# Attention scores in three PSUM banks with overlapping wide tiles, turned probabilities in three

## What was changed

Scores use banks 0 to 2 instead of 0 to 3. Each row tile has a fixed place: rows 0 and 3 bank 2, row 1 bank 0, row 2 bank 1, rows 4, 6 and 7 banks 0-1, row 5 banks 1-2. `SHARED_WITH[i]` says how many rows back the last one lies that used one of these banks; TensorE waits for its exponential. Rows 3, 4 and 5 move one slot earlier. Bank 3 becomes a third bank for turned chunks. Two banks for FFN statistics move with it.

```diff
-SCORE_SLOT = [1, 2, 3, 5, 6, 8, 9, 11]
+SCORE_SLOT = [1, 2, 3, 4, 5, 7, 9, 11]
+SCORE_BANK = [2, 0, 1, 2, 0, 1, 0, 0]
+SHARED_WITH = [3, 2, 3, 3, 2, 1, 1, 1]
...
-        s_ps = [bank(0, 2), bank(2, 2)]
-        pT_ps = [bank(4), bank(5)]
+        s_ps = [bank(0, 2), bank(1, 2), bank(2)]
+        pT_ps = [bank(4), bank(5), bank(3)]
...
         def stat_ps(f):
-            return bank(2 + f) if f < 2 else bank(4 + f % 2)
+            return bank(f) if f < 2 else bank(4 + f % 2)
...
# TensorE, scores(g, i)
-                if n >= 2:
-                    pe.wait_ge(exp_done, n - 1)
+                if n >= SHARED_WITH[i]:
+                    pe.wait_ge(exp_done, n - SHARED_WITH[i] + 1)
...
-                    ins = three(pe, s_ps[n % 2][:, c:end], q[par][:, 0, rows_], q[par][:, 1, rows_],
+                    ins = three(pe, s_ps[SCORE_BANK[i]][:, c:end], q[par][:, 0, rows_], q[par][:, 1, rows_],
...
# TensorE, turn_probs(c)
-                if c >= 2:
-                    pe.wait_ge(pT_lo_done, c - 1)
+                if c >= 3:
+                    pe.wait_ge(pT_lo_done, c - 2)
...
-                    ins = pe.transpose(pT_ps[c % 2][:, o:o + P], probs[:, col:col + P], ident[:])
+                    ins = pe.transpose(pT_ps[c % 3][:, o:o + P], probs[:, col:col + P], ident[:])
...
```

More of the change, by code:

```diff
@@ L997, in exps @@
                     act.wait_ge(inv_done, NT * (g - 1))
-                act.activation(probs[:, p_column(i):p_column(i + 1)], s_ps[n % 2][:, 0:width], ACT.Exp,
+                act.activation(probs[:, p_column(i):p_column(i + 1)], s_ps[SCORE_BANK[i]][:, 0:width], ACT.Exp,
                                bias=neg_max[:, par, i:i + 1], scale=-1.0, accum_out=row_sum[:, par, i:i + 1]).then_inc(exp_done, 1)
@@ L1006, in turned_high @@
                     act.wait_ge(pv_done, c - TURNED + 1)
-                act.activation(pT_hi[:, c % TURNED, c0:], pT_ps[c % 2][:, c0:], ACT.Copy).then_inc(pT_hi_done, 1)
+                act.activation(pT_hi[:, c % TURNED, c0:], pT_ps[c % 3][:, c0:], ACT.Copy).then_inc(pT_hi_done, 1)
             def attended_high(c):
@@ L1310, in maxima @@
                     dve.wait_ge(mask_in, 16)
-                s = s_ps[n % 2][:, 0:(i + 1) * P]
+                s = s_ps[SCORE_BANK[i]][:, 0:(i + 1) * P]
                 dve.tensor_tensor_reduce(out=s, in0=s, in1=mask[:, (NT - 1 - i) * P:], scale=-1.0, scalar=-3.0 * MASKED, op0=ALU.add,
@@ L1331, in turned_low @@
                     dve.wait_ge(k_lo_made, 2)
-                dve.tensor_tensor(pT_lo[:, c % TURNED, c0:], pT_ps[c % 2][:, c0:], pT_hi[:, c % TURNED, c0:].bitcast(F32),
+                dve.tensor_tensor(pT_lo[:, c % TURNED, c0:], pT_ps[c % 3][:, c0:], pT_hi[:, c % TURNED, c0:].bitcast(F32),
                                   ALU.subtract).then_inc(pT_lo_done, 1)
```

## The computation

```python
h = _layernorm(x, axis=-1) * (1 + ca) + sa
# attention, for every batch and head
s = jnp.einsum('bhik,bhjk->bhij', q, k)        # q, k rotated and scaled
s = s - 1e+30 * mask                           # causal
p = jax.nn.softmax(s, axis=-1)
o = jnp.einsum('bhij,bhjv->bihv', p, v)
x = x + ga * (o.reshape(b, t, NH * DH) @ wo)
# FFN
h = _layernorm(x, axis=-1) * (1 + cb) + sb
x = x + gb * (relu(h @ W1 + b1) @ W2 + b2)
```

## The kernel as it stood

| | |
|---|---|
| median of 3 runs | 2726.89 us (2723.95 to 2728.72) |
| profiled execution | 2728.03 us, its span 2726.2 us |
| TensorE busy, whole span | 2627.7 us (96%) |
| VectorE, ScalarE, GpSimd busy, whole span | 61%, 45%, 45% |
| TensorE share of the chain that ended last | 85% |
| 900 to 1000 us (attention): TensorE busy | 99.80 of 100 us |
| same: VectorE, ScalarE, GpSimd busy | 77.61, 65.91, 70.01 of 100 us |
| same: granted TensorE clock | 1.00 of full speed |
| first and last transpose of probabilities begin | 603.8 and 1346.2 us |

### Profiler output for the unedited kernel

The page is one execution under the profiler, slowest core; times in us unless marked ns, Lnnn a source line. Parts: engine busy times, 40 slices in busy tenths (PEclk is TensorE's granted clock), DMA queues, the critical chain, the costliest instruction groups (busy, mean ns, idle before and its releaser), DMA issues.

```text
span 2726.2 us, 34526 instructions
## 1 busy us (share of the span) xinstructions
PE 2627.7 (96%) x12424; PEld 2172.3 (80%) x12424; DVE 1669.5 (61%) x2842; ACT 1237.5 (45%) x2251; POOL 1229.4 (45%) x802
## 2 busy tenths in 40 slices
PE   3999999998999999999889999999999899999999
PEld 1787888877888888888777888888887688888887
DVE  4454555438777777777655545444534866677676
ACT  2333333347666666666443333333333444444443
POOL 2333334448777777777455545454534220011110
PEclk7999999999999999999899999999999999999999
DMA  5987888843333333333256546554575677777775
GB/s 179 224 189 147 179 186 184 172 131 90 110 114 114 116 113 116 117 114 103 90 199 221 189 162 223 203 202 164 203 248 207 207 276 252 238 249 245 257 254 173
DMA packets 260970, 488.08 MB, mean 179 GB/s; under 512 B 45744, under 2 KB 82864, under 8 KB 260800
## 3 DMA queue, kind: packets, MB, share of 16 engines
q1 hardware_dynamic: 260800, 485.89, 58.2%
HBM read 284.35 MB, written 201.46 MB: 178 GB/s over the span
## 4 chain that ended last, share of the span: by engine, by line
PE 85%; DVE 5%; DMA 3%; ACT 2%; issue 2%; POOL 2%; SPq 1%; ACTq 0%; DVEq 0%; POOLq 0%
PE banks L334 27%; PE banks L336 26%; PE banks L335 26%; PE banks L773 4%; ACT probs L998 1%; DVE x_res L1350 1%; DVE pT_lo L1332 1%; DMA x1T<-x_res 1%; PE banks L696 1%; POOL w_s L1660 0%; POOL w L1660 0%; DMA ln_stats<-mean_rstd 0%; DMA qk_rows<-qk_stage 0%; DMA operand<-a_operands 0%; DVE x_out L1473 0%
## 5 line engine op out<-in xcount | busy, mean ns | idle before, releaser
L1602 POOL TENSOR_SCALAR probs<-probs,inv_sum 128x384 f32<-128x384 f32 (+5 forms) x256 | 387.1, 1520 | 207.3 <-DVE inv_sum L1319 203.9
L1115 ACT ACTIVATE operand_hi<-operand 128x512 fp32r<-128x512 f32 x448 | 281.1, 632 | 324.0 <-PE banks L336 288.1
L1451 DVE TENSOR_TENSOR operand_lo<-operand,operand_hi 128x512 fp32r<-128x512 f32 x448 | 327.9, 751 | 163.6 <-ACT operand_hi L1115 160.4
L334 PE MATMUL banks<-h2T_hi,w_hi 128*128 128x512 f32 x1024 | 398.8, 389 | 2.2 <-DVE h2T_lo L1423 1.2
L336 PE MATMUL banks<-h2T_hi,w_lo 128*128 128x512 f32 x1024 | 399.1, 390 | 0.0
L335 PE MATMUL banks<-h2T_lo,w_hi 128*128 128x512 f32 x1024 | 398.9, 390 | 0.0
L334 PE MATMUL banks<-operand_hi,w_combo_hi 128*128 128x512 f32 x896 | 351.3, 392 | 14.7 <-DVE operand_lo L1451 14.4
L336 PE MATMUL banks<-operand_hi,w_combo_lo 128*128 128x512 f32 x896 | 350.1, 391 | 0.0
L335 PE MATMUL banks<-operand_lo,w_combo_hi 128*128 128x512 f32 x896 | 350.0, 391 | 0.0
L1092 ACT ACTIVATE a_stage<-banks,b_columns 128x512 f32<-128x512 f32 x256 | 173.1, 683 | 258.3 <-PE banks L336 242.8
L1667 POOL TENSOR_SCALAR x_out<-x_out,mod_columns 128x1024 f32<-128x1024 f32 x32 | 65.2, 2057 | 439.2 <-DMA x_out<-x1T 439.1
(11 more groups left out here) (143 smaller groups left out, 5504.5 us busy)
## 6 DMA issues: line engine op xcount, KB each, us to landing
operand<-a_operands SPq DMA_DIRECT2D x224, 512.0 KB, 4.9
a_operands<-a_stage SPq DMA_DIRECT2D x64, 1024.0 KB, 4.7
a_operands<-a_stage SPq DMA_DIRECT2D x64, 768.0 KB, 3.9
qk_rows<-qk_stage SPq DMA_DIRECT2D x128, 256.0 KB, 4.2
xn<-in_x SPq DMA_DIRECT2D x16, 1024.0 KB, 6.2
xt<-in_xT SPq DMA_DIRECT2D x16, 1024.0 KB, 8.4
v_rows<-v_stage SPq DMA_DIRECT2D x64, 256.0 KB, 4.3
x_res<-in_xT SPq DMA_DIRECT2D x64, 256.0 KB, 2.6
```

The costliest lines, as they stand in the source:

```text
L334: pe.matmul(out, a_hi, b_hi, start=start, stop=False)
L1115: act.activation(op_hi[step % RINGS][:], operand[:, r % 4, step % 2, :], ACT.Copy).then_inc(op_hi_done, 1)
L1451: dve.tensor_tensor(op_lo[step % RINGS][:], operand[:, step // 2 % 4, step % 2, :], op_hi[step % RINGS][:].bitcast(F32), ALU.subtract).the ...
L1602: pool.tensor_scalar(p, p, inv_sum[:, g % 2, i:i + 1], None, ALU.mult).then_inc(norm_done, 1)
```

## Expected

The prediction took TensorE to bound the attention loop. Stalls of 1.36 us x 32 heads = 44 us, less 3 us given back by other waits, led to 2768 us, range 2738 to 2793; slower had chance 0.81.

## Measured

Slower: a run takes 1.2% more time than it did.

| | before | changed |
|---|---|---|
| median | 2726.30 us (2723.95 to 2728.72) | 2759.85 us (2759.02 to 2761.70) |
| ratio to before | | 1.0124, 95% interval 1.0109 to 1.0139 |
| span of the profiled execution | 2726.2 us | 2758.0 us |

The change makes the kernel 33.5 us slower; the two profiled spans differ by 31.8 us. Nearly all of that arises before the FFN: the first product of the FFN (h2T times w) begins 31.7 us later, and from there both kernels run alike. The next two fences are the rows of these matmuls, before and after (duration min/median/max in ns, first and last start in us).

The account below looks back on a forecast made before the run.

Parts of the forecast that it names:

- That attention is bound by TensorE, so a wait on it is a loss: Attention loop: TensorE idle only 1.3 us of 600, other engines have slack, so added stalls lie on the path.
- Two stalls of 0.66 and 0.7 us a head, 44 us: Score rows 5 and 6 on TensorE: stalls of about 0.66 and 0.7 us, 1.36 us x 32 heads = 44 us.
- That the exponential is late because it stands on ScalarE behind the eviction of a chunk turned only then: ScalarE, rows 4 to 7 in odd slots: row 4's exponential read would end at 912.01 us, stalling row 5 0.66 us.
- Less an estimated 3 us that other waits give back: Attention loop: other waits were estimated to give back 3 us of the 44 us lost to stalls.
- The way to the other side, a shorter restart behind each turn through the third bank: First matmul behind turns: 0.48 to 0.39 us if exponentials come in time, saving 17 us, about 2710 us; faster 0.09.

## Afterwards

### Why the prediction was right, and which term was too small

The main cause of the loss: with the new sharing, TensorE may start score rows 5, 6 and 7 only when the exponential of the row just before has read its bank. Put alone on four separate score banks, with rows 3, 4 and 5 already one slot earlier, that wait raised the time from 2717.80 to 2763.46 us: 45.7 us for the order of work, with no bank shared. Sharing the banks as well, with two banks for turned chunks still, added nothing measurable (2764.62 us).

- **That attention is bound by TensorE, so a wait on it is a loss.** Right. Nearly all of the loss lies ahead of the FFN, and the stalls stand on TensorE: 0.62 us in front of row 5 and 0.71 us in front of row 6 in a steady head, with 0.10 us more behind each until matmuls follow each other at 0.23 us again. The Trainium skill, Perfetto Trace Analysis, section "Matmuls", asks that independent matmul groups rotate through PSUM banks so that the eviction of one overlaps the next; the trace agrees, since rows 5 and 6 now wait out the exponential of rows 4 and 5.
- **Two stalls of 0.66 and 0.7 us a head, 44 us.** Right in place and size: 0.62 and 0.71 us in the trace, 45.7 us when the wait was added alone. The sum had left out the restart of the matmuls behind a stall, 0.2 us a head, and row 7's stalls in the first heads.
- **That the exponential is late because it stands on ScalarE behind the eviction of a chunk turned only then.** Right for most of the loss. With the exponentials of rows 4 and 5 put ahead of that eviction, and the banks and waits left as changed, the kernel took 2726.74 us, 33.1 us less. Row 6's stall went and row 5's fell to 0.19 us. So the wait costs most of its time through this place in ScalarE's queue, not because two slots are too short for maximum and exponential. That kernel is still 8.9 us slower than the one with the earlier slots alone.
- **"Less an estimated 3 us that other waits give back."** This is the term that was mis-sized: no row stood behind the 3 us, and about 14 us come back. Moving rows 3, 4 and 5 one slot earlier is worth 9.1 us by itself (2726.93 to 2717.80 us), which the prediction had not counted at all. The third bank for turned chunks is worth about 5 us (2764.62 to 2759.85 us; the intervals of the two ratios overlap, so this size is uncertain). With them the measured parts are -9.1 + 45.7 + 1.2 - 4.8 = 33.0 us, against the 41 us forecast. That the forecast is off by only 8 us is in part luck: it gave back 11 us too little, and it put at 44 us what measured 46.9 us (45.7 for the order, 1.2 for the shared banks).
- **Why the 9.1 us were overlooked.** The prediction read only that the matmul rows of the kernel before had stood idle for 1.3 us of 600. The waits for VectorE's low part of a turned chunk stood on the weight loads: 7.5 us in the same 600 us, one in each head. There, three transposes took 0.67 us until the next matmul; with the earlier slots they took 0.27 us. The rows show why the low part came late, though no run changes that alone: a division on VectorE in front of it took 0.99 us beside one of GpSimd's, and 0.49 us with the earlier slots. TensorE's busy time hides them: in the slice of 900 to 1000 us it was busy 99.80 us before and 100.00 us with the new slots alone, 0.2% apart, while the head took 23.05 and 22.67 us, 1.6% apart. The Trainium skill, Perfetto Trace Analysis, section "Identifying the Most-Contended Engine", says that matmul busy time is no good measure of how close TensorE is to its limit, and names among what to use instead the busy share of the weight loads; here their busy time in that slice rose to 87.14 us with the new slots alone, from 85.92 before.
- **The way to the other side, a shorter restart behind each turn through the third bank.** It did not come: the first matmul behind a turn still took 0.47 or 0.48 us in the changed kernel.

What stays open: how much of the third bank's 5 us is real. In steady heads it takes 0.09 us off one turn (0.90 to 0.81 us), some 2.3 us over 26 steady heads; where the rest lies is not shown. Open too is what three turned banks would be worth without the strict order: that wasn't tried, since scores in four banks leave no bank for it.

### What to carry to other kernels

When fewer PSUM banks make one tile wait for the reader of the tile before, price the wait from the trace: take the reader's end, including what stands in front of it in its engine's queue, and set it against the work that TensorE has in between. The order of the reader's queue can be worth as much as the bank: moving two exponentials ahead of an eviction won back 33 us. On a TensorE that looks full, look for waits on the weight loads and at the distance between the starts of matmuls, and time each part of a change by itself, since here one part gained 9 us and another lost 46.

### What was not expected of the hardware

VectorE's in-place division of 128x512 fp32 values in SBUF took 0.99 us when GpSimd was in the middle of its own division (920.68 us, inside 919.19 to 921.40) and 0.49 us when GpSimd was idle at its start (917.39 us); the mean of this operation over 700 to 1300 us was 738 ns before and 487 ns with the new slots. The Trainium skill, GPSIMD Engine Reference, section "1. Specifications", says that GpSimd's SBUF interfaces are shared with VectorE, with contention for VectorE instructions in a 2-port mode or with two SBUF inputs; these rows agree that the two disturb each other.

GpSimd was slowed as well: its 128x1024 subtraction for k took 2.39 us on average before and 3.34 us in the changed kernel, where VectorE's 1.22 us subtraction for v, which reads two SBUF tiles, had begun 0.13 us earlier (907.87 and 908.00). It ended 2.25 us after VectorE's, nearly its whole time alone; so it did with only the slots moved, where it began 0.57 us behind VectorE's and took 2.90 us. With two turned banks it went the other way round: the two began within 0.05 us (909.91 and 909.96), GpSimd's took 2.39 us, and VectorE's took 3.51 us and ended 1.07 us after it. So in these rows one of the two subtractions all but stood still until the other was done.
